# Third attention: dropped keys masked ahead of the exponentials, maxima as bias, sums left by the activations

### What is the reference?

```python
def _L3_attn_ref(x, Wq, bq, Wk, bk, Wv, bv, Wo, bo):      # D_MODEL 256, 16 heads, K_S = 32
    ...
    scores = jnp.einsum('bhqd,bhkd->bhqk', q, k) / math.sqrt(D_HEAD)
    causal = jnp.triu(jnp.ones((n, n), dtype=bool), k=1)
    scores = jnp.where(causal, neg_inf, scores)
    vals, idx = jax.lax.top_k(scores, K_S)
    masked = jnp.full_like(scores, -jnp.inf)
    masked = jnp.put_along_axis(masked, idx, vals, axis=-1, inplace=False)
    attn = jax.nn.softmax(masked, axis=-1)
    out = jnp.einsum('bhqk,bhkd->bhqd', attn, v)
    out = out.transpose(0, 2, 1, 3).reshape(b, n, D_MODEL)
    y = out @ Wo.T + bo
...
h = h + _L3_attn_ref(_layernorm(h, axis=-1), ...)
```

### What does the change do?

Behind the marking, VectorE now writes the minimum of the score and of (the negated, marked score + 2e38) over the four pieces, so dropped keys are hugely negative before the exponential. VectorE's maxima are written negated, and GpSimd's subtraction is gone. ScalarE takes the exponential in nine instructions, one for each piece, each with its column of negated maxima as bias; eight of them leave the sums of rows in `accum_out`. The last piece is still masked behind the exponential, and that operation now leaves its sum. VectorE's two summing reductions are gone.

```diff
@@ -46,6 +46,7 @@
 EPS = 1e-5
 NEG = -1e30
 TAKEN = -3e38
+HALF_TAKEN = 2e38
 LIMIT = 3.3e38
 GATHER_SEM = 109
 SEMS = 24
...
@@ -2146,14 +2147,6 @@
                 nc.gpsimd.tensor_tensor(negated[b % 4], m.mask3_twice[:, :], drop_of(score[b % 4]),
                                         ALU.subtract).then_inc(negated_ready, 1)
 
-            def subtract_max(b):
-                pool.wait_ge(max_ready, 2 * (b + 1))
-                pool.wait_ge(marked, b + 1)
-                s, high = score[b % 4], row_max[b % 4]
-                nc.gpsimd.tensor_tensor(easy_of(s), easy_of(s), wide(high[:, 0:NEASY], EASY), ALU.subtract)
-                nc.gpsimd.tensor_tensor(hard_of(s), hard_of(s), wide(high[:, NEASY:NTILE], SEQ),
-                                        ALU.subtract).then_inc(shifted, 1)
-
             def divide(b):
                 pool.wait_ge(total_ready, b + 1)
                 s, total = score[b % 4], row_sum[b % 4]
...
@@ -2171,8 +2164,6 @@
                 if has(b):
                     divide(b)
                     set_out_values(b)
-                if has(b + 2):
-                    subtract_max(b + 2)
             staged(step)
 
         @block.tensor
...
@@ -2245,8 +2236,15 @@
                 nc.scalar.copy(score[b % 4], m.bank(SCORES + b % 2, TOP_W)).then_inc(scores_taken, 1)
 
             def exp(b):
-                act.wait_ge(shifted, b + 1)
-                nc.scalar.activation(score[b % 4], score[b % 4], ACT.Exp).then_inc(exp_ready, 1)
+                act.wait_ge(marked, b + 1)
+                if b >= 4:
+                    act.wait_ge(weights_ready, b - 3)
+                high, total = minus_max[b % 4], row_sum[b % 4]
+                for j in range(NTILE):
+                    of = easy_of(score[b % 4])[:, j, :] if j < NEASY else hard_of(score[b % 4])[:, j - NEASY, :]
+                    ins = nc.scalar.activation(of, of, ACT.Exp, bias=high[:, j:j + 1],
+                                               accum_out=total[:, j:j + 1] if j < NTILE - 1 else None)
+                ins.then_inc(exp_ready, 1)
 
             def take_turned(b):
                 act.wait_ge(turned, b + 1)
...
@@ -2306,10 +2304,10 @@
                 c = b % 4
                 dve.wait_ge(scores_taken, b + 1)
                 if b >= 4:
-                    dve.wait_ge(shifted, b - 3)
-                s, high = score[c], row_max[c]
-                nc.vector.tensor_reduce(high[:, 0:NEASY], easy_of(s), AX_X, ALU.max).then_inc(max_ready, 1)
-                nc.vector.tensor_reduce(high[:, NEASY:NTILE], hard_of(s), AX_X, ALU.max).then_inc(max_ready, 1)
+                    dve.wait_ge(exp_ready, b - 3)
+                s, high = score[c], minus_max[c]
+                nc.vector.tensor_reduce(high[:, 0:NEASY], easy_of(s), AX_X, ALU.max, negate=True)
+                nc.vector.tensor_reduce(high[:, NEASY:NTILE], hard_of(s), AX_X, ALU.max, negate=True)
                 dve.wait_ge(negated_ready, b + 1)
                 drop = [(j, negated[c][:, j * SEQ:(j + 1) * SEQ]) for j in range(NDROP)]
                 first, rest = [(NDROP, last_of(s))], [(NDROP, left[c])]
...
@@ -2321,21 +2319,17 @@
                 some = top8[c][:, 0:NDROP, :]
                 rounds(nc.vector.tensor_tensor(some, some, m.drop_limit[:, :].rearrange("p (j e) -> p j e", e=8),
                                                ALU.max))
-                take(b, drop + rest).then_inc(marked, 1)
+                rounds(take(b, drop + rest))
+                nc.vector.scalar_tensor_tensor(out=drop_of(s), in0=negated[c], scalar=HALF_TAKEN, in1=drop_of(s),
+                                               op0=ALU.add, op1=ALU.min).then_inc(marked, 1)
 
             def finish(b):
                 c = b % 4
                 s, total = score[c], row_sum[c]
-                dve.wait_ge(marked, b + 1)
                 dve.wait_ge(exp_ready, b + 1)
-                nc.vector.scalar_tensor_tensor(out=drop_of(s), in0=negated[c], scalar=-1e35, in1=drop_of(s),
-                                               op0=ALU.is_gt, op1=ALU.mult)
                 sums(nc.vector.scalar_tensor_tensor(out=last_of(s), in0=left[c], scalar=-1e35, in1=last_of(s),
-                                                    op0=ALU.is_lt, op1=ALU.mult))
-                if b >= 4:
-                    dve.wait_ge(weights_ready, b - 3)
-                nc.vector.tensor_reduce(total[:, 0:NEASY], easy_of(s), AX_X, ALU.add)
-                sums(nc.vector.tensor_reduce(total[:, NEASY:NTILE], hard_of(s), AX_X, ALU.add))
+                                                    op0=ALU.is_lt, op1=ALU.mult,
+                                                    accum_out=total[:, NTILE - 1:NTILE]))
                 nc.vector.reciprocal(total[:, 0:NTILE], total[:, 0:NTILE]).then_inc(total_ready, 1)
 
             def step(b):
```

More of the change, by code:

```diff
@@ L2088, in attend_top @@
     top8 = [a.rearrange("p (j e) -> p j e", j=NDROP + 1) for a in room(P, (NDROP + 1) * 8, 4)]
-    row_max, row_sum = room(P, 16, 4), room(P, 16, 4)
+    minus_max, row_sum = room(P, 16, 4), room(P, 16, 4)
     head_of = m.head_of[:, :]
@@ L2107, in attend_top @@
     with stage(nc, "cleared", "room_cleared", "mask_ready", "q_out_ready", "v_out_ready", "scores_ready", "scores_taken",
-               "negated_ready", "max_ready", "shifted", "exp_ready", "marked", "total_ready", "weights_ready", "turned",
+               "negated_ready", "exp_ready", "marked", "total_ready", "weights_ready", "turned",
                "turned_taken", "out_ready", "out_taken", "sum_step", "round_step") as (
-            block, cleared, room_cleared, mask_ready, q_out_ready, v_out_ready, scores_ready, scores_taken, negated_ready, max_ready,
-            shifted, exp_ready, marked, total_ready, weights_ready, turned, turned_taken, out_ready, out_taken,
+            block, cleared, room_cleared, mask_ready, q_out_ready, v_out_ready, scores_ready, scores_taken, negated_ready,
+            exp_ready, marked, total_ready, weights_ready, turned, turned_taken, out_ready, out_taken,
             sum_step, round_step):
```

### Where does the old version spend its time?

One profiled execution on the slowest core, in us unless ns is written; L12 is line 12 of the kernel. 1 busy time (PEld: TensorE's weight loads), 2 busy tenths in 40 slices (PEclk: granted clock), 3 DMA queues, 4 the chain that ended last, 5 costly groups with the idle time before them and its releaser, 6 DMA issues. The chain is left out here.

```text
span 1683.5 us, 23569 instructions
## 1 busy us (share of the span) xinstructions
PE 1386.1 (82%) x7921; PEld 955.8 (57%) x7982; DVE 826.4 (49%) x2032; ACT 591.6 (35%) x1358; POOL 558.3 (33%) x669
## 2 busy tenths in 40 slices
PE   7998998777777775788849989899889957679998
PEld 4766675333343354677737768666656544446555
DVE  2122225668888858444443439623330559964222
ACT  2444346754545411233320124451332123333233
POOL 1000001279887800556558236200002046740000
PEclk9999998889999985799955679999879975867999
DMA  7111108000000020699922100020000200000000
GB/s 265 47 48 34 50 2 336 1 0 0 1 0 1 0 78 27 182 292 294 282 74 59 46 1 2 10 92 1 0 26 0 100 1 2 2 2 1 0 1 27
DMA packets 57655, 100.53 MB, mean 60 GB/s; under 512 B 13251, under 2 KB 35892, under 8 KB 55132
## 3 DMA queue, kind: packets, MB, share of 16 engines
q1 hardware_dynamic: 37212, 79.71, 13.8%
q0 software_dynamic: 9408, 9.65, 2.4%
q10 hardware_dynamic: 10944, 9.97, 1.7%
HBM read 78.81 MB, written 26.38 MB: 62 GB/s over the span
## 5 line engine op out<-in xcount | busy, mean ns | idle before, releaser
L1055 PE MATMUL ps<-s,ident 128*128 128x345 f32 (+1 forms) x384 | 145.9, 504 | 36.5 <-POOL s L1148 36.0
L1055 PEld LDWEIGHTS ps<-s,ident 128*128 128x128 f32 x384 | 69.2, 196 | 86.3 <-POOL s L1148 59.5
L1148 POOL TENSOR_TENSOR s<-s,wa 128x690 f32<-128x690 f32 (+1 forms) x64 | 106.5, 1672 | 18.9 <-DVE s L1184 17.3
L1576 PE MATMUL ps<-big 128*128 128x128 f32 x616 | 86.2, 284 | 23.8 <-DMA big<-in_experts 17.0
L1576 PEld LDWEIGHTS ps<-big 128*128 128x128 f32 x616 | 75.9, 194 | 33.5 <-DVE big L1638 18.0
L1093 ACT ACTIVATE s<-big,small 128x340 f32<-128x340 f32 (+1 forms) x120 | 65.1, 591 | 82.2 <-DVE s L1184 52.1
L1547 POOL DMA_INDIRECT big<-x_rows,block_idx x80 | 81.9, 1023 | 32.0 <-POOL idle L1546 24.6
L897 POOL TENSOR_TENSOR xn<-s 128x1104 f32<-128x1104 f32 x2 | 5.0, 2521 | 263.5 <-SPq L93 263.5
L292 PE MATMUL ps<-big,wa 128*128 128x256 f32 (+1 forms) x352 | 86.3, 405 | 3.0 <-DVE h L2559 2.3
L187 PE MATMUL ps<-pick,ident_bf 128*128 128x512 bf16 x182 | 71.2, 429 | 12.8 <-POOL big L2125 5.4
L405 ACT ACT_TABLE_LOAD x15 | 19.2, 1283 | 171.8 <-PEq L93 171.8
(11 more groups left out here) (347 smaller groups left out, 3222.1 us busy)
## 6 DMA issues: line engine op xcount, KB each, us to landing
big<-in_experts SPq DMA_DIRECT2D x80, 256.0 KB
y_rows<-zeros SPq DMA_DIRECT2D x1, 13824.0 KB, 38.1
big<-in_experts SPq DMA_DIRECT2D x80, 128.0 KB
y_rows<-big ACTq DMA_DIRECT2D x76, 128.0 KB
wa<-in_w SPq DMA_DIRECT2D x8, 1024.0 KB, 4.9
wb<-in_pick SPq DMA_DIRECT2D x1, 2048.0 KB, 13.5
wa<-in_fc_q SPq DMA_DIRECT2D x2, 1024.0 KB, 5.9
wb<-in_mw SPq DMA_DIRECT2D x1, 2048.0 KB, 8.0
```

What stands on the lines that cost most here:

```text
L1055: ins = nc.tensor.matmul(m.bank(Y, width[g]), m.ident[:, :], seen[s % 2][:, e * width[g]:(e + 1) * width[g]], start=False, stop=i == PAIRS ...
L1148: nc.gpsimd.tensor_tensor(both(seen[s % 2], width[g]), both(state[s % 3], width[g]), c_rows[:, 2 * i:2 * i + 2, 0:width[g]], ALU.mult).the ...
L1576: ins = nc.tensor.matmul(m.ps[:, to:to + P], w[r][:, half * D + k * P:half * D + (k + 1) * P], xt[r][:, k * P:(k + 1) * P], start=k == 0, ...
```

### How fast was the old version?

| what | value |
|---|---|
| median of 3 runs | 1677.73 us (1674.03 to 1681.0) |
| the profiled execution's own time | 1685.31 us |
| its span in the profile | 1683.5 us |
| TensorE (PE) busy | 1386.1 us, 82% |
| VectorE (DVE) busy | 826.4 us, 49% |
| ScalarE (ACT) busy | 591.6 us, 35% |
| GpSimd (POOL) busy | 558.3 us, 33% |

### What was expected?

The prediction took a loop through ScalarE, GpSimd and TensorE to set the third attention's pace, with ScalarE's in-order activations delaying the copy: 1677.7 + 2.5 (steps) + 4.8 (filling) + 2.3 (draining) = 1687 us, range 1679 to 1702.

### Did it help?

Run time went up by 1.0%.

The changed kernel takes 1698.27 us (median of 4 runs, 1696.99 to 1699.22); the kernel before, run beside it, takes 1679.37 us (4 runs, 1674.03 to 1686.15). The ratio is 1.0102, with a 95% interval of 1.0077 to 1.0127: slower by about 1%, or 18.9 us.

A forecast was written before the change was run, and what follows sets the result against it.

The forecast's parts named there:

- the upper end: Top of the predicted range, 1702 us: accumulator sums on ScalarE of 0.3 us each, paid in every step.
- a way to no slowdown: ScalarE's sums under 0.1 us each, nine activations fit into 2.87 us, only filling and draining cost: about 1682 us.
- the loop runs through the copy, GpSimd's division and TensorE: Third attention, steady part: no engine is full; a loop through four engines, including GpSimd's negation, sets the pace.
- GpSimd's subtraction and VectorE's sums are outside it: Steady part: removing GpSimd's 757 ns subtraction buys nothing, as GpSimd idles before the next negation; VectorE has slack too.
- the nine activations take 3.1 us: ScalarE's exponential of a batch: about 1.8 us for nine activations, plus eight sums estimated at 0.16 each.
- they overshoot the 2.87 us: Steady part, start of the exponential to next copy: overshoot of 0.23 in some 11 steps, 2.5 us.
- filling the pipeline costs 4.8 us: While the loop fills, copy directly follows exponential: second and third batches delay it by about 2.4 us each.
- draining costs 2.3 us: At the end of the stage the last two exponentials are exposed, some 2.3 us.
- the one pace for the whole stage: Steady part: the 2.87 us between exponential start and next copy was applied to all of some 11 steps.

### Why the direction was right and the sum was not

The main cause: the nine activations with their eight sums take 2.9 us in place of 0.59, and they stand in ScalarE's in-order queue ahead of the copy of the next scores, a link of the loop that sets the pace. The kernel before with these nine activations alone took 1699.09 us, as much as the whole change (1698.27 us against 1679.37). The whole change with one activation in their place took 1680.87 us (ten executions, 1677.48 to 1693.88). And the whole change with the copy placed ahead of the nine activations took 1677.07 us (ten executions, 1667.56 to 1685.02), with all the work still there. So it is their place in the queue that costs, not the work as such, nor what the change does on VectorE and GpSimd.

The prediction was 1687 us, slower, in a range of 1679 to 1702. It had the direction and the place right, ScalarE's queue ahead of the copy. That 1698.27 lies inside the range is luck: the upper end stood for sums of 0.3 us each, paid in every step, and a sum adds about 0.09. The prediction also named a way to no slowdown: sums of under 0.1 us each, nine activations that fit into the gap, about 1682 us. At 1.2 GHz just that came true, and the kernel took 16 us more all the same. Step by step:

- That the loop runs through the copy, GpSimd's division and TensorE, and that GpSimd's subtraction and VectorE's sums are outside it: the runs agree. The changed kernel with one activation, without the subtraction and without these sums, is not faster than the kernel before (ratio 1.0028, 0.9998 to 1.0058).
- That the nine activations take 3.1 us, of which eight sums take 0.16 each: nearly right in sum, not in its parts. They take 2.9 us. Without sums they take 2.16, not 1.8; a sum adds about 0.09.
- That they overshoot the 2.87 us between the start of the exponential and the next copy by 0.23 us in 11 steps, 2.5 us in all: this fell away. At 1.2 GHz they just fit, and a step is 10.5 us in both kernels.
- That filling the pipeline costs 4.8 us: 3.9 us measured up to the fifth copy, of which 0.85 came back up to the ninth.
- That draining costs 2.3 us: 0.2 measured, though TensorE's mean clock in that last stretch was 0.84 after and 0.73 before, which hides some of it.
- The step that failed is the one pace for the whole stage. The gap of 2.87 us was read from one step at 1.2 GHz and taken for all. In the kernel before, TensorE ran at 2.4 GHz for some four steps in the middle of the stage, three of them whole; there the scores are made in 1.29 us, the copy started 1.45 us behind the exponential, and a step took 7.0 to 7.3 us. Nine activations do not fit into 1.45 us. In the changed kernel's trace the copy came 1.4 us after the scores there, and the five steps around this stretch took 11.6 us longer. That is most of the stage's 14.7 us, and the prediction had no term for it.

The rows of the kernel before that show the shorter gap (exponential, scores and copy of one step at 2.4 GHz):

```profile
1447.23 0.58 ACT L2249 ACTIVATE big<-big 128x473 f32<-128x473 f32 x1
1447.35 1.29 PE L2194 MATMUL ps<-big 128*64 128x32 f32 x36
1448.68 0.55 ACT L2245 COPY big<-ps 128x473 f32<-128x473 f32 x1 [0.87 <-PE ps L2194]
```

That the pipeline gives up its 7 us steps with the activations ahead of the copy, and has them with the copy first, the runs show. The late copy alone, 1.4 us in each of some four steps, would make about 5.6 us, an estimate from these rows. The other part of the 11.6 us is put down to TensorE spending less time at 2.4 GHz, which no run separates: over the whole stage its mean granted clock was 0.67 before, 0.63 after, 0.57 with the nine activations alone and 0.70 with the copy first. The clock is not the whole of it: with the nine activations left in place and their sums moved to VectorE it was 0.69, and a whole step at 2.4 GHz still took 9.0 us, in part because the activations there waited for VectorE. Ahead of the fall to the lower clock TensorE was waiting for a division for 3.8 us in the changed kernel, against 2.7 to 3.0 us in the whole steps at 2.4 GHz before. Whether these longer waits are what made the clock fall earlier was not tried and stays open. The split by stretches is from one execution of each kernel.

The rival that the trace after suggested, VectorE standing still behind GpSimd, is real but costs no time in the changed kernel: with GpSimd's queries left out the masking of the last piece fell from 1434 to 232 ns, and the kernel still took 1697.64 us.

### What carries over to other kernels?

An engine's idle time ahead of a wait is a gap of a certain length, and that length can change within one stage: read it in every stretch, above all where TensorE's granted clock is higher, before work is put into it. On an engine that works in order, work that nobody waits for soon belongs behind the short operation that the loop waits for; putting two calls in the other order gave back the 1% here. Splitting one wide activation into tiles, to save sums elsewhere, pays a start-up for each tile (0.59 us for 473 columns in one became 2.16 us in nine, without the sums), so it has to stand where the engine is idle anyway.

### What did the hardware show that was not expected?

- An activation with a bias per partition takes 340 ns on 69 columns and 310 ns on 32; one over 473 columns without such a bias takes 593 ns. The Trainium skill, "ScalarE: Activation LUTs", section "What ACT_TABLE_LOAD costs", gives about 280 ns + 0.833 ns for each column for an activation with such a bias, and an overlap of about 93 ns between neighbours. By that page 69 and 32 columns would take 337 and 307 ns, an estimate with which this trace agrees.
- The accumulator's read is an instruction of its own on ScalarE, 189 ns long, but in a row of activations it adds only about 0.09 us (2.90 us with eight of them, 2.16 without).
- VectorE's operation on two tensors of 69 columns took up to 2.98 us in steps where it ended together with GpSimd's multiplication that sets out the queries, and 232 ns on average when that multiplication was left out. The Trainium skill, "SBUF — State Buffer", section "Who interferes with whom", says that a VectorE instruction with two inputs in SBUF contends with a GpSimd instruction that reads SBUF. These runs agree.
